# Interact in high/low parts for every tile, with the order of the last rounds changed

### What is the reference?

```python
e = jnp.stack([tbl_f[ids[:, f]] for f in range(26)], axis=1)   # 512 x 26 x 64
x = layer_norm(dense_t @ Wd.T, gd, bd)
y = layer_norm(jnp.einsum('bnd,ed->bne', e, Ws), gs, bs)
y = jnp.einsum('bne,pn->bep', y, Wsi)
y = jnp.swapaxes(layer_norm(y, gsi, bsi), 1, 2)                # 512 x 32 x 128
T = jnp.concatenate([x[:, None, :], y], axis=1)
Z = jnp.einsum('bnd,bmd->bnm', T, T)
out = layer_norm(Z[:, TRIL_I, TRIL_J] @ Wl.T, gl, bl)          # 528 -> 512
h = jnp.concatenate([out * mask, dense_t], axis=1)             # 384 kept
h = jnp.maximum(h @ W_top1 + b_top1, 0.0)
h = jnp.maximum(h @ W_top2 + b_top2, 0.0)
y = h @ W_top3
```

### What does the change do?

- `interact` takes three float32r products for each block of z (high with high, high with low, low with high) in place of one float32 product; `interact_low` holds the third. ScalarE makes the high part (`high_main`) and VectorE the block of x and the low parts (`high_x`, `split_z`), at the end of a tile's first following round (c = 0).
- In the tail, tile 2's interact ends ahead of the last `e_gram`; its statistics come ahead of the last `rows_sum`; its `turn_z` comes ahead of the last `project`.
- The result of tiles 0 and 1 (`first_y`) is made in another bank at the start of the tail.
- The last tile's `merge` is in two parts, three quarters of the groups (EARLY) ahead of the last chunk's.

```diff
--- before.py
+++ after.py
@@ -55,6 +55,7 @@
 
 
 ALL_GROUPS = (0, GROUPS // 2)
+EARLY, LATE = (0, GROUPS // 2 - CG), (GROUPS // 2 - CG, GROUPS // 2)
 MOVE_X = 2 * CG * ITEM
 FIRST = 4
 Z_PARTS = (range(0, 3), range(3, KX))
@@ -172,7 +173,7 @@
         p_y = ctx.enter_context(nc.psum_tensor("p_y", [P, 2, 512], F32))
         last_o, last_t, last_z = (p_tr, p_eg), p_u[0], p_gr
         last_h1 = [p_y[:, 0, :], p_y[:, 1, :]]
-        first_y, middle_y, last_y = p_u[0], p_o, p_tr
+        first_y, middle_y, last_y = p_eg, p_o, p_tr
         dense_banks = [p_u[0][:, :], p_u[1][:, :], p_y[:, 0, :], p_y[:, 1, :]]
 
         ids_in, ws_in, wsi_in, x_in, w1_in, bias_in, wl_in, mlp_in = (
@@ -305,7 +306,7 @@
 
             def move_x(k, bank, at, span):
 
-                pe.wait_ge(merged, k + 1)
+                pe.wait_ge(merged, k + (2 if k == LAST else 1))
                 if k < LAST:
                     pe.wait_ge(gr_copied, CHUNKS * k + CHUNKS)
                 for b in range(4):
@@ -392,32 +393,37 @@
             def interact(k, js, bank=p_o):
 
                 if js[0] == 0:
-                    pe.wait_ge(we_ready, KX)
                     wait(pe, h2_ready, k)
-                    pe.wait_ge(z_moved, k + 1)
-                    pe.wait_ge(sum_placed, k + 1)
+                    pe.wait_ge(we_split, KX)
+                    pe.wait_ge(z_early, k + 1)
                 for j in js:
                     if j == JX:
-                        pe.wait_ge(x_moved, k + 1)
-                    last = pe.matmul(bank[:, :], z_q[:, k % 2, j, :, :].rearrange("p b g -> p (b g)"), we[:, j, :], start=(j == 0),
-                                     stop=(j == KX - 1))
-                if js[-1] == KX - 1:
-                    last.then_inc(fin_done, 1)
+                        pe.wait_ge(z_high, k + 1)
+                    for weight in (we_h, we_l):
+                        pe.matmul(bank[:, :], z_h[:, j, :, :].rearrange("p b g -> p (b g)"), weight[:, j, :],
+                                  start=(j == 0 and weight is we_h), stop=False, skip_group_check=True)
+
+            def interact_low(k, bank=p_o):
+
+                pe.wait_ge(z_split, 2 * k + 2)
+                for j in range(KX):
+                    last = pe.matmul(bank[:, :], z_l[:, j, :, :].rearrange("p b g -> p (b g)"), we_h[:, j, :],
+                                     start=False, stop=(j == KX - 1), skip_group_check=True)
+                last.then_inc(fin_done, 1)
 
             def last_interact(k):
 
                 pe.wait_ge(y_normed, 2 * ROUNDS)
-                pe.wait_ge(we_split, KX)
-                pe.wait_ge(z_early, 1)
+                pe.wait_ge(z_early, k + 1)
                 for j in range(KX):
                     if j == JX:
-                        pe.wait_ge(z_high, 1)
+                        pe.wait_ge(z_high, k + 1)
                     for weight in (we_h, we_l):
                         for half, bank in enumerate(last_o):
                             pe.matmul(bank[:, 0:OUT_HALF], z_h[:, j, :, :].rearrange("p b g -> p (b g)"),
                                       weight[:, j, half * OUT_HALF:(half + 1) * OUT_HALF],
                                       start=(j == 0 and weight is we_h), stop=False, skip_group_check=True)
-                pe.wait_ge(z_split, 2 * 1)
+                pe.wait_ge(z_split, 2 * k + 2)
                 for half, bank in enumerate(last_o):
                     for j in range(KX):
                         last = pe.matmul(bank[:, 0:OUT_HALF], z_l[:, j, :, :].rearrange("p b g -> p (b g)"),
@@ -602,6 +608,7 @@
                         move_main(k - 1, p_o, ALL_GROUPS)
                     if c == 1:
                         interact(k - 1, range(2, KX))
+                        interact_low(k - 1)
                     if c == 2:
                         pe.wait_ge(mlp_in, 32)
                         hidden1(k - 1)
@@ -609,27 +616,28 @@
                         hidden2(k - 1)
 
             q, k = ROUNDS - 1, LAST
+            pe.wait_ge(h2_ready, k - 1)
+            pe.wait_ge(prod_done, q - 1)
+            result(first_y, slice(0, (k - 1) * P))
             transposes(q - 1)
             fields(q - 2)
+            pe.wait_ge(y_ready, 1)
             e_gram(q - 1)
-            interact(k - 1, range(0, 1))
+            interact(k - 1, range(0, 2))
             project(q - 2)
             sample_gram(q - 3)
-            interact(k - 1, range(1, 2))
+            interact(k - 1, range(2, 4))
             fields(q - 1)
-            interact(k - 1, range(2, 3))
+            interact(k - 1, range(4, KX))
             transposes(q)
-            interact(k - 1, range(3, 4))
+            interact_low(k - 1)
             e_gram(q)
             project(q - 1)
-            interact(k - 1, range(4, KX))
+            sample_gram(q - 2)
             fields(q)
-            sample_gram(q - 2)
+            pe.wait_ge(u_copied, q)
+            turn_z(k - 1, p_u[0])
             project(q)
-            turn_z(k - 1, p_u[1])
-            pe.wait_ge(h2_ready, k - 1)
-            pe.wait_ge(u_copied, ROUNDS - 1)
-            result(first_y, slice(0, (k - 1) * P))
             sample_gram(q - 1)
             hidden1_by_parts(k - 1)
             sample_gram(q)
@@ -790,7 +798,7 @@
 
             def merge(k, span=ALL_GROUPS):
 
-                dve.wait_ge(gr_copied, CHUNKS * k + CHUNKS)
+                dve.wait_ge(gr_copied, CHUNKS * k + CHUNKS - (0 if span[1] == ALL_GROUPS[1] else 1))
                 dve.copy_predicated(
                     group_cols(k, slice(2, 2 + BLOCKS), span),
                     second[:, :].unsqueeze(2).unsqueeze(2).to_broadcast(
@@ -803,6 +811,24 @@
                 dve.tensor_tensor(we_l[:, j, :], we[:, j, :], we_h[:, j, :].bitcast(F32),
                                   ALU.subtract).then_inc(we_split, 1)
 
+            def high_x(k):
+
+                if k < LAST:
+                    dve.wait_ge(x_moved, k + 1)
+                dve.wait_ge(sum_placed, k + 1)
+                dve.wait_ge(zx_clear, 1)
+                wait(dve, fin_done, k)
+                dve.tensor_copy(z_h[:, JX, :, :], z_q[:, k % 2, JX, :, :]).then_inc(z_high, 1)
+
+            def split_z(k, main):
+
+                dve.wait_ge(z_early, k + 1)
+                dve.tensor_tensor(z_l[:, 0:JX, :, :], main, z_h[:, 0:JX, :, :].bitcast(F32),
+                                  ALU.subtract).then_inc(z_split, 1)
+                dve.wait_ge(z_high, k + 1)
+                dve.tensor_tensor(z_l[:, JX, :, :], z_q[:, k % 2, JX, :, :], z_h[:, JX, :, :].bitcast(F32),
+                                  ALU.subtract).then_inc(z_split, 1)
+
             def place_late(k):
 
                 dve.wait_ge(x_turned, 1)
@@ -810,15 +836,8 @@
                     last = dve.tensor_copy(quad_cols(k, rows_of(quadrant), slice(JX, KX), ALL_GROUPS),
                                            moved(p_u[1], rows_of(quadrant), 0, 1, ALL_GROUPS))
                 link(last)
-                dve.wait_ge(sum_placed, k + 1)
-                dve.wait_ge(zx_clear, 1)
-                dve.tensor_copy(z_h[:, JX, :, :], z_q[:, k % 2, JX, :, :]).then_inc(z_high, 1)
-                dve.wait_ge(z_early, 1)
-                dve.tensor_tensor(z_l[:, 0:JX, :, :], p_u[0][:, :].rearrange("p (j b g) -> p j b g", j=JX, b=4),
-                                  z_h[:, 0:JX, :, :].bitcast(F32), ALU.subtract).then_inc(z_split, 1)
-                dve.wait_ge(z_high, 1)
-                dve.tensor_tensor(z_l[:, JX, :, :], z_q[:, k % 2, JX, :, :], z_h[:, JX, :, :].bitcast(F32),
-                                  ALU.subtract).then_inc(z_split, 1)
+                high_x(k)
+                split_z(k, p_u[0][:, :].rearrange("p (j b g) -> p j b g", j=JX, b=4))
 
             def out_stats(k):
                 dve.wait_ge(fin_done, k + 1)
@@ -878,6 +897,9 @@
                 rows_scale(q + 1)
                 norm_sum(q, 1)
                 norm_scale(q)
+                if k >= 1 and c == 0:
+                    high_x(k - 1)
+                    split_z(k - 1, z_q[:, (k - 1) % 2, 0:JX, :, :])
                 if q == 0:
                     mixing()
                 if k >= 1 and c == 1:
@@ -895,18 +917,19 @@
             norm_sum(q - 2, 0)
             norm_sum(q - 2, 1)
             norm_scale(q - 2)
+            out_stats(k - 1)
             rows_sum(q)
             rows_scale(q)
-            out_stats(k - 1)
+            out_scale(k - 1)
             norm_sum(q - 1, 0)
             norm_sum(q - 1, 1)
-            out_scale(k - 1)
             norm_scale(q - 1)
             norm_sum(q, 0)
             norm_sum(q, 1)
             norm_scale(q)
+            merge(k, EARLY)
             add_dense(k - 1)
-            merge(k)
+            merge(k, LATE)
             place_late(k)
             last_out(k)
             gain_last_z(k)
@@ -983,6 +1006,11 @@
                                           moved(bank, rows_of(quadrant), at, 1, span), ACT.Copy)
```

(16 more changed lines are left out.)

### What does the profiler show before the change?

One profiled execution on the slowest core, in us unless ns is written; L12 is line 12 of the kernel. 1 busy time (PEld: TensorE's weight loads), 2 busy tenths in 40 slices (PEclk: granted clock), 3 DMA queues, 4 the chain that ended last, 5 costly groups with the idle time before them and its releaser, 6 DMA issues.

```text
span 171.2 us, 4796 instructions
## 1 busy us (share of the span) xinstructions
PE 144.6 (84%) x1897; PEld 103.3 (60%) x1897; DVE 108.8 (64%) x420; ACT 79.7 (47%) x192; POOL 104.1 (61%) x114
## 2 busy tenths in 40 slices
PE   1791799599929649996999999989998999998985
PEld 1660466366428535655789674659785565587883
DVE  3798334688732684867676784767776867964400
ACT  3021335535474564543665564374547453832043
POOL 5797777777777777777777777777777700000000
PEclk9999579999996996999999999999999999999999
DMA  5601561281111111111111111111111100000000
GB/s 182 240 9 23 132 253 30 42 314 34 27 33 23 27 30 27 27 27 28 26 32 23 35 23 34 24 33 28 27 31 27 30 12 0 4 4 0 4 2 0
DMA packets 4952, 8.15 MB, mean 48 GB/s; under 512 B 2105, under 2 KB 2617, under 8 KB 4802
## 3 DMA queue, kind: packets, MB, share of 16 engines
q0 software_dynamic: 3328, 3.41, 10.2%
q1 hardware_dynamic: 1298, 3.99, 6.5%
q10 hardware_dynamic: 304, 0.45, 0.8%
HBM read 7.84 MB, written 0.00 MB: 46 GB/s over the span
## 4 chain that ended last, share of the span: by engine, by line
POOL 52%; PE 21%; issue 17%; DMA 3%; ACT 2%; DVE 2%; DVEq 0%; ACTq 0%
POOL e L285 52%; PE p_o L402 3%; PE p_gr L388 2%; PE p_u L352 2%; DMA e<-in_table,index 2%; PE p_y L461 2%; PE p_o L472 2%; DMA rows_in<-in_rows_in 2%; PE p_eg L337 1%; PE p_u L500 1%; PE p_y L374 1%; DVE z_s L794 1%; PE p_tr L417 1%; PE p_eg L417 1%; PE p_u L327 1%
## 5 line engine op out<-in xcount | busy, mean ns | idle before, releaser
L285 POOL DMA_INDIRECT e<-in_table,index x104 | 101.9, 979 | 32.6 <-issue 31.4
L777 DVE TENSOR_REDUCE ss<-sq 128x16 f32<-128x512 f32 x32 | 21.5, 681 | 14.4 <-ACT sq L947 14.4
L759 DVE SCALAR_TENSOR_TENSOR prod<-e,p_eg 128x64 f32<-128x64 f32 x104 | 16.0, 217 | 17.7 <-PE p_eg L337 17.5
L352 PE MATMUL p_u<-wt,e 128*128 128x192 f32 (+4 forms) x128 | 21.6, 314 | 0.5 <-DVE e L771 0.4
L352 PEld LDWEIGHTS p_u<-wt,e 128*128 128x128 f32 x128 | 19.9, 197 | 2.6 <-DVE e L771 1.5
L787 DVE TENSOR_TENSOR items<-p_y,rs 128x512 f32<-128x512 f32 x30 | 19.3, 686 | 1.3
L301 PE MATMUL p_tr<-setup,e 128*128 128x128 f32 x52 | 9.6, 303 | 12.0 <-DMA e<-in_table,index 12.0
L337 PE MATMUL p_eg<-gram_w,e_t 128*128 128x128 f32 x104 | 15.9, 295 | 2.8 <-ACT e_t L930 2.6
L947 ACT ACTIVATE sq<-p_y 128x512 f32<-128x512 f32 x30 | 16.1, 589 | 4.5 <-PE p_y L374 4.5
L301 PEld LDWEIGHTS p_tr<-setup,e 128*128 128x128 f32 x52 | 6.4, 150 | 18.4 <-DMA e<-in_table,index 11.3
L337 PEld LDWEIGHTS p_eg<-gram_w,e_t 128*128 128x128 f32 x104 | 14.1, 205 | 5.2 <-ACT e_t L930 4.0
(11 more groups left out here) (173 smaller groups left out, 218.0 us busy)
## 6 DMA issues: line engine op xcount, KB each, us to landing
e<-in_table,index POOLq DMA_INDIRECT x104, 2.4
wl<-in_wl SPq DMA_DIRECT2D x1, 1280.0 KB, 5.8
w<-in_w SPq DMA_DIRECT2D x1, 768.0 KB, 5.1
dense_wd<-in_dense_wd SPq DMA_DIRECT2D x1, 641.0 KB, 5.0
w_w<-in_w_w SPq DMA_DIRECT2D x1, 513.0 KB, 6.3
w_dense<-in_w_dense SPq DMA_DIRECT2D x1, 512.0 KB, 5.7
wsi_touch<-in_wsi_touch ACTq DMA_DIRECT2D x1, 247.0 KB, 5.2
setup<-in_setup ACTq DMA_DIRECT2D x1, 160.5 KB, 2.9
```

The costliest lines, as they stand in the source:

```text
L285: pool.indirect_dma_start(e[:, t, :], None, a["table"], bass.IndirectOffsetOnAxis(ap=index[:, t:t + 1], axis=0),).then_inc(first_rows if t ...
L352: last = pe.matmul(p_u[bk % 2][:, (b0 - bk * CB) * PROJ:(b1_ + 1 - bk * CB) * PROJ], e[:, at:at + 2, :].rearrange("p h d -> p (h d)"), wt[ ...
L759: last = dve.scalar_tensor_tensor(prod[:, t * DIM:(t + 1) * DIM], e[:, at + t, :], 1.0 / EMB, p_eg[:, t * DIM:(t + 1) * DIM], ALU.mult, AL ...
L777: dve.tensor_reduce(ss2[:, h, :], sq[:, h, :].rearrange("p (b j) -> p b j", j=PROJ), AX_X, ALU.add).then_inc(ss2_done, 1)
```

### How fast was the old version?

| | before |
|---|---|
| time, median of 3 runs | 172.99 us (172.33 to 173.1) |
| the profiled execution's own time, and its span | 173.25 us, 171.2 us |
| granted TensorE clock, mean | 0.96 |
| TensorE busy | 144.6 us (84%) |
| VectorE busy | 108.8 us (64%) |
| ScalarE busy | 79.7 us (47%) |
| GpSimd busy | 104.1 us (61%) |

### What did the forecast say?

GpSimd's gathers set the pace until the last ids land, then a chain through all engines; 2.7 us added against a 1.63 us wait (about 1.1 later), plus 0.3, less 0.5, gives +0.9: 173.9 us, range 172.5 to 174.9.

### What happened to the run time?

New time over old: 1.0152, so slower.

| | before | changed |
|---|---|---|
| time, median | 172.99 us | 176.9 us (175.06 to 178.21) |
| ratio of comparable executions | 1 | 1.0152, interval 1.0092 to 1.0212 |
| the profiled execution, and its span | 173.25 us, 171.2 us | 178.21 us, 176.4 us |

The change made the kernel slower, by about 2.6 us (1.52% of 173). The profiled execution had a lower granted clock (0.942) than the two that the ratio rests on (175.06 us at 0.961, 175.91 us at 0.951), so it shows a larger loss than the ratio, 5.2 us of span.

The account below looks back on a forecast made before the run.

Parts of the forecast that it names:

- Only the final rounds can move the time: Before the tail: last transposes still wait 0.29 us for gathered rows, so work saved before about 139.4 us is mostly lost.
- VectorE as the engine that pays: Tail: VectorE's low part of tile 2 (1.2 us) and output statistics (0.9) come ahead of row sums of rounds 14 and 15.
- The tail, +0.9 us: Tail: row sums about 1.1 us later, z's gain ahead of a norm root 0.3 more, the merge 0.5 back: +0.9 us.
- the last row sums: Tail, round 15: 2.7 us of work put ahead, against VectorE's 1.63 us wait, starts them about 1.1 us later.
- The late part of the merge: End of the tail: splitting the merge shortens the last predicated copy from 0.73 to perhaps 0.25 us, a real 0.5 us.
- High/low products at 0.215 us each: Interact: a product takes about 0.43/2 us, three replace a float32 block, 0.65 against 0.86, about 1.1 us a tile.

### Why was the prediction wrong?

**The main cause.** Ahead of tile 0's interact VectorE had to make the low parts of z (0.22, 0.68 and 0.28 us, new) and, behind them, the last two low weights (1.28 us, which nothing had needed until the last tile). Tile 0's interact now waits for those weights: TensorE stopped for 2.47 us and then ran for 4 us at a granted clock of 0.54 to 0.60. The 4.2 us that the profiled execution lost in this stretch are 0.83 of a longer wait for ScalarE, whose new high copy (0.63 us) stands ahead of one that TensorE needs, 2.47 of the stop and about 1.4 of the clock, less the 0.5 that the cheaper products saved. With the low weights all made one round earlier, and nothing else altered, the kernel took 173.1 us against 173.22 for the kernel before (ratio 0.997, interval 0.9919 to 1.002), where the change as made had a ratio of 1.0152.

**"Only the final rounds can move the time."** This step failed. The prediction took a wait of 0.29 us for the last gathers as a sign that work before the tail hardly counts, and held that in tiles 0 and 1 the change would only lengthen the waits for gathers. That 0.29 us was idle time of the weight loads alone; the matmuls ran on through it (138.83 to 139.91). A wait for a gather swallows savings, but it covers a delay only up to its own length, and TensorE's last two in the trace of before were 0.34 and 0.35 us, ahead of rounds 13 and 14. The changed kernel came to round 7 5.7 us late (83.34 against 77.63, the 1.6 us from before the change's work included), to round 14 5.2 us late (136.50 against 131.34), and waited for no gather in between. How much there is to absorb differs between executions: with one wait added to tile 0's interact the kernel before took 0.72% longer in the timed runs (173.81 against 172.59 us), but in its traced execution later waits for gathers took the stop back. The prediction followed the diff's new waits in the tail and did not ask, for the same new wait on the low weights in the first tile, when VectorE makes them. The trace of before had the answer: VectorE's last two low weights ran from 71.5 to 72.8 us, the float32 interact from 71.15.

**VectorE as the engine that pays.** Right as a mechanism, wrong in place. The new work on the shared engines was priced for the tail, ahead of the row sums of rounds 14 and 15, where there was idle time to take it in. It did harm ahead of tile 0's interact, where VectorE's low weights lay behind it. When each block waited for its own weight only, 1.0% of the 1.5% came back (173.45 us); the rest showed up as a longer stop for tile 0's z, 2.58 us against 1.37. Here the wait that was removed moved to the next one on the same engine's queue.

**The tail, +0.9 us.** The sum of the terms for the tail was wrong in sign. With the tail and tile 2's parts alone the kernel took 171.4 us against 172.59 (ratio 0.9928, 0.9895 to 0.9962). Of the terms: the last row sums were to start 1.1 us later and started 0.64 later; of that only 0.21 was left at the last sample gram, because the output statistics (0.70) that now stand ahead of the row sums had stood behind them on the same path: they were moved and not added, and the prediction carried the delay on to the end. The late part of the merge took 0.30 against 0.73, which was foreseen as 0.25. By the trace the merge ends 0.2 us earlier. The timed gain is larger, and where the rest comes from stays open.

**High/low products at 0.215 us each.** Nearly (it was read from bias products of the same 512 columns): 0.93/4 = 0.23 us in the tail at full clock, so by this sum 0.16 us a block and 0.8 us a tile, not 1.1.

**The lower clock.** The prediction had no term for it. The granted clock fell right after the 2.47 us stop, and after the 2.58 us stop when each block waited for its own weight; it stayed at 1.00 when the first stop was filled with float32 products. The Trainium skill, "TensorE: Matmul & The Clock Gate", section "What's actually happening", says that the array's clock is passed by a gate set by how busy the array has recently been, with 1.2 and 2.4 GHz as its two levels. These two traces agree: 0.54 after the stop, 1.00 with it filled. The clock also differs where the work does not: from 65 to 70 us, ahead of the change, 0.56 was granted in the execution of the changed kernel and 0.74 in that of the kernel before.

### What carries over to other kernels?

- When a change makes an early user of something that was made at leisure (here the low weights, first needed by the last tile), look up when each of its pieces is finished and what the maker now does ahead of them. The Trainium skill, "Perfetto Trace Analysis", section "Optimization Strategy", advises to find the gaps on the engine in question and the semaphore that ends each; here that names one gap of 2.47 us and its maker, and moving two instructions of VectorE one round forward took the loss away.
- A short wait for a transfer absorbs a delay only up to its own length. Before writing off a stretch as covered, add up the waits that follow it, in more than one trace: they differ between executions.
- If relaxing a wait gives back only a part, read the next wait on the same engine's results before looking elsewhere.

### What did the runs show of the hardware that was not expected?

A stop of 2.47 us (the changed kernel, ahead of tile 0's interact) and one of 2.58 us (each block waiting for its own weight, ahead of tile 0's z) were each followed by about 4 us at a granted clock of 0.57 and 0.60; stops of 1.37 and 1.48 us ahead of tile 0's z were not. The length of a stop alone doesn't decide. Ahead of the transposes of round 5, stops of 3.23 us (tiles 0 and 1 in float32) and 3.16 us (low weights made early) were followed by 1.00, and one of 1.91 us (the kernel before with one wait added) by 0.56 and 0.58.

In one execution the lower clock cost 1.3 to 1.6 us, over half as much as the stop itself: with the stop filled, an interact that began 1.27 us later left the round at the same time.
